# Moving three elementwise products of a 16-step recurrence between VectorE and GpSimd

## The chip, the cores and the metric

One Trainium2 chip, one core of it. The metric is the device time of one execution in microseconds; a lower one is better. TensorE, VectorE, ScalarE, GpSimd and the DMA queues of SyncE run their own instruction streams and wait for one another by semaphores.

## The reference

The program is two blocks of a gated network on x of 4 x 256 x 256 (batch, sequence, width). Each adds to x, times tanh of a gate, the result of one stage: a selective state-space model on a context of 4 x 256 x 128, a mixture of 8 experts, an attention with 32 heads on the same context, and a second mixture of experts, each behind a layer norm. Only the first stage is touched. Its core, for 256 channels e, 16 state components n and 256 positions t:

```
delta = softplus(dt_proj_w @ dt_lo + dt_proj_b)
step(state, (d_t, B_t, C_t, u_t)):
    dA    = exp(d_t[..., None] * A)
    state = state * dA + (d_t * u_t)[..., None] * B_t[:, None, :]
    y_t   = einsum('ben,bn->be', state, C_t)
y = (y + D * u) * silu(z)
```

## The kernel before, in words

Everything is in float32 except where the text says otherwise. Channels lie on the 128 partitions in two halves (e = 0 and 1), the 4 x 256 positions in one row of 1024 columns (TOK). The recurrence is not done position by position: for each of the 16 components n, one scan instruction of VectorE runs through the 1024 columns of a half (h = dA * h + dBu), and the sequences of the batch are kept apart by a very large delta in each first column, which makes dA zero there.

Before the loop, TensorE projects, VectorE does the short convolution (L269 and L272, beside GpSimd's preparation of angles for the attention, L915 to L928), and delta and du = delta * u are formed (L290 to L310).

The loop is `step` in `ssm_dve`, `ssm_pe`, `ssm_pool` and in the loop of `ssm_act`, 16 turns on each engine. In one turn n:
- TensorE spreads row n of B over all partitions into PSUM banks 0 and 1, and row n of C into banks 2 and 3 (`spread`, L388; the factors are bfloat16 in three parts), and adds hC of each half into the PSUM accumulators of y (`add_y`, L394, float32 through an identity matrix). All float32 passes of TensorE stand as several records.
- ScalarE forms dA of both halves by Exp (L492) and copies C from PSUM to SBUF (L496, c_sb, two buffers).
- VectorE multiplies du by B from PSUM for both halves (L318), scans both halves (L324), and multiplies the first half of h by C from PSUM (L329).
- GpSimd multiplies the second half of h by the copy of C (L444).

dA and h have room for their data as follows: dA has two buffers by the parity of n, dBu, h and hC have one for each half. So the scan of the second half waits until GpSimd has used the second half of h of the turn before (semaphore hC1), the first product with B until the scans of the turn before are over (semaphore scan), and a product with C until TensorE has added the last one (semaphore Y). The order on each engine is the order in the code.

After the loop VectorE multiplies the accumulators by silu(z) (L340), TensorE transposes (L431), VectorE adds to X (L344), and the next stage begins: its layer norm needs X, and its weights are loaded behind the transposes.

Of the kernel before, what the change touches and what calls it, by code (L numbers as in the profile page):

```python
# [7 lines left out]
ALU = mybir.AluOpType  # L8
# [6 lines left out]
P = 128  # L15
BATCH, SEQ, DM = 4, 256, 256
NT = BATCH * SEQ // P
TOK = BATCH * SEQ
# [48 lines left out]
def program(nc, a, out):  # L67
    ctx = ExitStack()
    with ctx:
# [6 lines left out]
        ps = ctx.enter_context(nc.psum_tensor("ps", [P, 8, 512], F32))  # L76
# [119 lines left out]
        def ln_act(act, n):  # L196
            for th in range(2):
                for c in range(2):
# [5 lines left out]
        sbs = Region()  # L204
# [21 lines left out]
        delta = sbs("delta", [P, 2, TOK])  # L226
        du = sbs("du", [P, 2, TOK])
        bc = sbs("bc", [96, 3, TOK])
        bc3 = sbs("bc3", [96, TOK], BF16)
        dA = sbh("dA", [P, 2, 2, TOK])  # L230
        dBu = sbs("dBu", [P, 2, TOK])
        h = sbh("h", [P, 2, TOK])
        c_sb = sbs("c_sb", [P, 2, TOK])
        hC = sbh("hC", [P, 2, TOK])
        sz = t_abs[:, :, :].rearrange("p e (b l) -> p e b l", b=BATCH)
        gy = t_exp

        names = ["wT", "wTc", "ctxT_ps", "ctxT", "xin_ps", "xpad", "conv", "u", "xdbl_ps",
                    "dt_lo", "bc_cp", "bc_r", "bc3", "dt_ps", "v", "abs", "exp", "plus", "log",
                    "delta", "du", "far", "na", "B", "C", "dA", "dBu", "scan", "Y", "sz", "gy",  # L240
                    "yT", "X1", "zero", "rows", "C_sb", "hC0", "hC1"]
        S = {n: sem("ssm_" + n) for n in names}

        def ssm_dve(dve):
# [66 lines left out]

            def step(n, s):
                psB = ps[:, 0:2, :].rearrange("p k n -> p (k n)")
                psC = ps[:, 2:4, :].rearrange("p k n -> p (k n)")
                dve.wait_ge(S["B"], n + 1)
                dve.wait_ge(S["scan"], 4 + 2 * n)
                for e in range(2):
                    nc.vector.tensor_tensor(dBu[:, e, :], du[:, e, :], psB, ALU.mult).then_inc(S["dBu"], 1)  # L318
                for e in range(2):
                    dve.wait_ge(S["dBu"], 2 * n + e + 1)  # L320
                    dve.wait_ge(S["dA"], 2 * n + e + 1)
                    if e:
                        dve.wait_ge(S["hC1"], n + 1)
                    nc.vector.tensor_tensor_scan(h[:, e, :], dA[:, s, e, :], dBu[:, e, :], 0.0,  # L324
                                                 ALU.mult, ALU.add).then_inc(S["scan"], 1)
                dve.wait_ge(S["C_sb"], n + 1)
                dve.wait_ge(S["scan"], 4 + 2 * n + 1)
                dve.wait_ge(S["Y"], 2 * n + 1)
                nc.vector.tensor_tensor(hC[:, 0, :], h[:, 0, :], psC, ALU.mult).then_inc(S["hC0"], 1)  # L329


            dve.sem_inc(S["scan"], 4)
            with dve.Fori(0, DS // 2) as i:
# [14 lines left out]
        def ssm_pe(pe):  # L348
            pe.wait_ge(ld_const, 16 * 4)
            pe.wait_ge(ld_ssm, 16 * SSM_LOADS)  # L350
            for e in range(2):
                nc.tensor.transpose(ps[:, 4, e * P:(e + 1) * P], in_w[:, e, :], ident[:, :])
                nc.tensor.transpose(ps[:, 5, e * 64:e * 64 + 40], x_w[:, e * P:(e + 1) * P], ident[0:40, 0:40])
                mm = nc.tensor.transpose(ps[0:DR, 6, e * P:(e + 1) * P], dt_w[:, e, :], ident[:, :])
            mm.then_inc(S["wT"], 1)
            pe.wait_ge(ld_ctx, 16)
            for th in range(2):
                for q in range(4):
                    mm = nc.tensor.transpose(ps[:, 2 + th, q * P:(q + 1) * P], ctx_in[:, 4 * th + q, :], ident[:, :])
                mm.then_inc(S["ctxT_ps"], 1)  # L360
            angles_pe(pe)

            pe.wait_ge(S["wTc"], 8)
            for e in range(2):
                for th in range(2):
                    if not e:
                        pe.wait_ge(S["ctxT"], th + 1)
                    nc.tensor.matmul(ps[:, 4 + 2 * e + th, :], in_wT[:, e * P:(e + 1) * P],
                                     ctxT[:, th * 512:(th + 1) * 512], start=True, stop=True).then_inc(S["xin_ps"], 1)

            pe.wait_ge(S["u"], 2)
            pe.wait_ge(T["red"], 1)
            for th in range(2):
                for k in range(2):
                    mm = nc.tensor.matmul(ps[0:96 + DR, th, :], x_wT[:, k, :], u[:, k, th * 512:(th + 1) * 512],
                                          start=(k == 0), stop=(k == 1))
                mm.then_inc(S["xdbl_ps"], 1)
            pe.wait_ge(S["dt_lo"], 2)
            for e in range(2):
                for th in range(2):  # L380
                    mm = nc.tensor.matmul(ps[:, 4 + 2 * e + th, :], dt_wT[:, e * P:(e + 1) * P],
                                          dt_lo[:, th * 512:(th + 1) * 512], start=True, stop=True)
                mm.then_inc(S["dt_ps"], 1)

            def spread(bank, row, done):

                for th in range(2):
                    mm = nc.tensor.matmul(ps[:, bank + th, :], rows_bf[:, row, :], bc3[:, th * 512:(th + 1) * 512],  # L388
                                          start=True, stop=True)
                mm.then_inc(done, 1)  # L390

            def add_y(e):
                for th in range(2):
                    mm = nc.tensor.matmul(ps[:, 4 + 2 * e + th, :], ident[:, :], hC[:, e, th * 512:(th + 1) * 512],  # L394
                                          start=False, stop=False, skip_group_check=True)
                mm.then_inc(S["Y"], 1)

            pe.wait_ge(S["bc3"], 3)
            pe.wait_ge(S["rows"], 1)
            spread(0, 0, S["B"])  # L400
            spread(2, DS, S["C"])

            pe.wait_ge(S["far"], 2)
            for e in range(2):
                for th in range(2):
                    mm = nc.tensor.matmul(ps[:, 4 + 2 * e + th, :], diag[:, e, :], u[:, e, th * 512:(th + 1) * 512],
                                          start=True, stop=False, skip_group_check=True)
                mm.then_inc(S["Y"], 1)

            def step(n, more=True):  # L410
                if more:
                    pe.wait_ge(S["dBu"], 2 * n + 2)
                    spread(0, n + 1, S["B"])
                pe.wait_ge(S["hC0"], n + 1)
                add_y(0)
                if more:
                    pe.wait_ge(S["C_sb"], n + 1)
                    spread(2, DS + n + 1, S["C"])
                pe.wait_ge(S["hC1"], n + 2)
                add_y(1)  # L420

            with pe.Fori(0, DS - 1) as n:
                step(n)
            step(DS - 1, more=False)
            for b in range(BATCH):
                for lh in range(2):
                    for e in range(2):
                        if b == 0 and lh == 0:
                            pe.wait_ge(S["gy"], e + 1)
                        at = b * SEQ + lh * P  # L430
                        mm = nc.tensor.transpose(ps[:, b, lh * 256 + e * P:lh * 256 + (e + 1) * P],  # L431
                                                 gy[:, e, at:at + P], ident[:, :])
                mm.then_inc(S["yT"], 1)

        def ssm_pool(pool):

            pool.sem_inc(S["hC1"], 1)
            with pool.Fori(0, DS // 2) as i:
                for s in range(2):
                    n = 2 * i + s  # L440
                    pool.wait_ge(S["C_sb"], n + 1)
                    pool.wait_ge(S["scan"], 4 + 2 * n + 2)
                    pool.wait_ge(S["Y"], 2 * n + 2)
                    nc.gpsimd.tensor_tensor(hC[:, 1, :], h[:, 1, :], c_sb[:, s, :], ALU.mult).then_inc(S["hC1"], 1)  # L444

        def ssm_act(act):

# [38 lines left out]
            act.wait_ge(S["far"], 2)  # L486
            with act.Fori(0, DS // 2) as i:
                for s in range(2):
                    for e in range(2):

                        act.wait_ge(S["scan"], 4 * i + 2 * s + e + 1)
                        nc.scalar.activation(dA[:, s, e, :], delta[:, e, :], ACT.Exp,  # L492
                                             scale=neg_a[:, e, bass.ds(2 * i + s, 1)]).then_inc(S["dA"], 1)
                    act.wait_ge(S["hC1"], 2 * i + s + 1)
                    act.wait_ge(S["C"], 2 * i + s + 1)
                    nc.scalar.copy(c_sb[:, s, :], ps[:, 2:4, :].rearrange("p k n -> p (k n)")).then_inc(S["C_sb"], 1)  # L496
# [1294 lines left out]
```

## Time and profile before

| | us |
|---|---|
| median of 3 runs | 844.25 (840.45 to 845.04) |
| the profiled execution's own time | 843.19 |
| its span in the profile | 841.4 |
| TensorE busy (matmul) | 676.4 (80%) |
| VectorE busy | 553.2 (66%) |
| ScalarE busy | 343.8 (41%) |
| GpSimd busy | 135.4 (16%) |

The shares are means over stages with different limits; the recurrence is the stretch from about 75 to 206 us. In the rows below, times of start are from the span's start; PE is TensorE's matmul, DVE is VectorE, ACT is ScalarE and POOL is GpSimd; the names arena and arena_high are the two large SBUF tensors in which the tiles of this stage lie, and ps is PSUM. In brackets stands how long the engine was idle before, and what ended the idle time. An instruction's duration contains whatever holds it up after it has been issued.

### The profile page before, as it was taken

How to read it: one execution, taken by the hardware profiler on the slowest of the kernel's cores; microseconds unless marked ns; L12 is line 12 of the kernel's file. 1: busy time of each engine (PE TensorE's matmuls, PEld its weight loads, DVE VectorE, ACT ScalarE, POOL GpSimd, SP SyncE). 2: the span in 40 equal slices, each digit the busy share in tenths (PEclk: the TensorE clock that was granted, in tenths of full speed). 3: DMA queues.
4: the chain of work that ended last, by engine and by line, in shares of the span. 5: the costliest groups of instructions: out<-in, count | busy, mean ns of one | idle time of the engine just before them, and what ended most of it. 6: DMA issues, size and time to landing. Idle time of an engine off the chain costs nothing.

```text
span 841.4 us, 10451 instructions
## 1 busy us (share of the span) xinstructions
PE 676.4 (80%) x3440; PEld 441.4 (52%) x3441; DVE 553.2 (66%) x934; ACT 343.8 (41%) x458; POOL 135.4 (16%) x100
## 2 busy tenths in 40 slices
PE   1453676686769999994989999999753999999993
PEld 1111232233558888884444344343442888888871
DVE  3479999996996565655656666762446565666534
ACT  1254443434433333430505444445022665566630
POOL 0811122221770000000000000000002222222110
PEclk9866989877869999996959999999855999999996
DMA  4100000000200111102000000000911931111104
GB/s 90 38 0 0 0 0 0 0 0 1 75 25 27 50 37 37 50 1 100 1 0 1 2 1 1 2 1 1 309 51 32 333 123 37 37 36 33 31 19 157
DMA packets 32187, 36.59 MB, mean 43 GB/s; under 512 B 6762, under 2 KB 28509, under 8 KB 32157
## 3 DMA queue, kind: packets, MB, share of 16 engines
q1 hardware_dynamic: 29948, 30.16, 11.2%
q0 software_dynamic: 2208, 6.03, 2.4%
q8 instruction: 18, 0.29, 0.1%
q14 instruction: 13, 0.10, 0.0%
HBM read 31.08 MB, written 5.11 MB: 43 GB/s over the span
## 4 chain that ended last, share of the span: by engine, by line
PE 70%; DVE 16%; issue 8%; DMA 2%; ACT 2%; SPq 1%; POOL 1%; DVEq 0%; ACTq 0%; POOLq 0%
PE ps L712 10%; PE ps L1545 10%; PE ps L1530 8%; PE ps L997 8%; PE ps L1021 6%; PE ps L724 6%; PE ps L394 4%; PE ps L1042 4%; PE ps L1539 2%; DVE arena_high L324 2%; DMA posT<-in_fside_BxSx 2%; PE ps L985 2%; DVE arena L269 2%; DVE xn L179 1%; PE ps L1053 1%
## 5 line engine op out<-in xcount | busy, mean ns | idle before, releaser
L997 PE MATMUL ps<-arena 32*128 32x512 f32 x256 | 105.8, 718 | 1.1 <-DVE arena L1171 1.0
L394 PE MATMUL ps<-arena_high,ident 128*128 128x512 f32 x128 | 74.8, 715 | 38.0 <-DVE arena_high L329 38.0
L1171 DVE TENSOR_REDUCE arena<-ps 128x2 f32<-128x512 f32 x128 | 83.2, 688 | 29.4 <-PE ps L997 28.4
L712 PE MATMUL ps<-xr,gu_r 128*128 128x512 f32 x384 | 95.2, 405 | 7.2 <-DVE gu_r L638 3.9
L1635 DVE TENSOR_TENSOR up_r<-arena,up_r 128x1024 fp32r<-128x1024 f32 x46 | 56.3, 1226 | 65.3 <-ACT up_r L1587 65.3
L1127 ACT ACTIVATE arena_high<-ps 128x1024 f32<-128x1024 f32 x64 | 63.0, 1022 | 68.4 <-PE ps L1026 68.4
L1545 PE MATMUL ps<-arena,arena_high 128*128 x368 | 85.0, 385 | 1.9 <-ACT arena_high L1597 1.9
L712 PEld LDWEIGHTS ps<-xr,gu_r 128*128 128x128 f32 x384 | 74.0, 196 | 23.3 <-DVE gu_r L638 3.9
L1545 PEld LDWEIGHTS ps<-arena,arena_high 128*128 128x128 f32 x368 | 69.3, 193 | 11.1 <-issue 2.1
L1530 PE MATMUL ps<-up_r,xt_r 128*128 128x512 f32 x276 | 71.1, 407 | 3.0 <-DVE xt_r L1638 3.0
L184 POOL TENSOR_TENSOR rstd<-vareps,minushalf 128x8 f32<-128x8 f32 x4 | 8.5, 2134 | 392.4 <-DVE vareps L174 392.4
L324 DVE TENSOR_TENSOR_SCAN arena_high<-arena_high,arena 128x1024 f32<-128x1024 f32 x32 | 71.4, 2271 | 0.0
L1021 PE MATMUL ps<-arena 32*128 32x512 f32 x256 | 69.1, 647 | 0.5 <-DVE arena L1189 0.5
L394 PEld LDWEIGHTS ps<-arena_high,ident 128*128 128x128 f32 x128 | 27.5, 225 | 70.4 <-DVE arena_high L329 46.3
L1530 PEld LDWEIGHTS ps<-up_r,xt_r 128*128 128x128 f32 x276 | 51.6, 194 | 13.8 <-DVE up_r L1635 2.3
L1587 ACT CAST up_r<-arena 128x1024 fp32r x46 | 48.3, 1052 | 15.0 <-DVEq L1433 15.0
L724 PE MATMUL ps<-d_r,h_r 128*128 128x256 f32 x384 | 50.9, 291 | 4.3 <-DVE h_r L673 4.3
L724 PEld LDWEIGHTS ps<-d_r,h_r 128*128 128x128 f32 x384 | 50.3, 199 | 5.8 <-DVE h_r L673 4.5
L1597 ACT ACTIVATE arena_high<-arena_high 128x512 f32<-128x512 f32 x46 | 28.3, 632 | 60.8 <-DVE arena_high L1649 60.8
L997 PEld LDWEIGHTS ps<-arena 32*128 32x128 f32 x256 | 34.9, 205 | 32.1 <-DVE arena L1171 25.7
L444 POOL TENSOR_TENSOR arena_high<-arena_high,arena 128x1024 f32<-128x1024 f32 x16 | 32.0, 1998 | 94.9 <-DVE arena_high L324 82.8
L496 ACT COPY arena<-ps 128x1024 f32<-128x1024 f32 x16 | 16.2, 1012 | 70.6 <-PE ps L388 70.6
(281 smaller groups left out, 1043.9 us busy)
## 6 DMA issues: line engine op xcount, KB each, us to landing
arena<-in_L_ffn_w SPq DMA_DIRECT2D x16, 1024.0 KB, 7.9
arena<-in_L_ffn_Wg SPq DMA_DIRECT2D x8, 256.0 KB, 2.9
arena<-in_L_ffn_Wu SPq DMA_DIRECT2D x8, 256.0 KB, 3.5
arena<-in_L_ffn_Wd SPq DMA_DIRECT2D x8, 256.0 KB, 2.7
X<-in_x SPq DMA_DIRECT2D x1, 1024.0 KB, 6.5
xn_d<-xn SPq DMA_DIRECT2D x1, 1024.0 KB, 4.5
xn<-y_d SPq DMA_DIRECT2D x2, 512.0 KB, 4.4
xnT<-y_d SPq DMA_DIRECT2D x2, 512.0 KB, 6.3
```

The lines of the kernel that those rows point to most:

```text
L324: nc.vector.tensor_tensor_scan(h[:, e, :], dA[:, s, e, :], dBu[:, e, :], 0.0, ALU.mult, ALU.add).then_inc(S["scan"], 1)
L394: mm = nc.tensor.matmul(ps[:, 4 + 2 * e + th, :], ident[:, :], hC[:, e, th * 512:(th + 1) * 512], start=False, stop=False, skip_group_chec ...
L712: mm = nc.tensor.matmul(ps[:, 2 * f + g, :], gu_r[:, slot, wp, g, c, f * P:(f + 1) * P], xr[:, xp, c, th * 512:(th + 1) * 512], start=(c = ...
L724: mm = nc.tensor.matmul(ps[:, 4 + 2 * th + t // 2, (t % 2) * 256:(t % 2) * 256 + 256], h_r[:, th, hp, f, t * P:(t + 1) * P], d_r[:, wp, f, :],
L997: nc.tensor.matmul(ps[:, ring_bank(n), :], group(qT, r)[:, un, q0:q0 + P], group(km, r)[:, un, b, 2 * jp:2 * jp + 2, :].rearrange("p j k - ...
L1021: nc.tensor.matmul(ps[:, 2 * (p % 2) + i, :], group(kT, r)[:, un, k0:k0 + P], group(qm, r)[:, un, b, 2 * jp:2 * jp + 2, :].rearrange("p j ...
L1127: nc.scalar.activation(probs[:, o % 2, kc, half, :, :, :].rearrange("p r j q -> p (r j q)"), ps[:, 2 * (p % 2):2 * (p % 2) + 2, :].rearran ...
L1171: v.tensor_reduce(out, ps[:, ring_bank(n), :].rearrange("p (j k) -> p j k", j=2), AX.X, ALU.max, negate=True).then_inc(T["ring"], 1)
L1530: mm = nc.tensor.matmul(ps[:, half, :], xt_r[:, x, c, :], up_r[:, w, c, half * 512:(half + 1) * 512], start=(k == 0), stop=(k == len(parts ...
L1545: mm = nc.tensor.matmul(ps[:, 4, 0:DM], h1[:, f, :], w_sb[:, bass.ds(e, 1), 1, f * DM:(f + 1) * DM].rearrange("p o n -> p (o n)"), start=( ...
L1587: nc.scalar.copy(up_r[:, 0, :, half * 512:(half + 1) * 512], up_weights(e, half)).then_inc(M["w_hi"], 1)
L1635: v.tensor_tensor(up_r[:, 1, :, at], up_weights(e, half), up_r[:, 0, :, at].bitcast(F32), ALU.subtract).then_inc(M["w_lo"], 1)
```

## The change

A tile b_sb (two buffers) and a semaphore B_sb are added; ScalarE copies B of each turn from PSUM to b_sb. GpSimd does the second half's product with B from that copy and both products with the copy of C; VectorE keeps the first half's product with B, still from PSUM, and both scans. The semaphore dBu is split in dBu0 and dBu1; the scans wait for hC of their half of the turn before; ScalarE's copy of B waits for hC0 of the turn before.

```diff
@@ ssm_dve, step
-                psC = ps[:, 2:4, :].rearrange("p k n -> p (k n)")
-                dve.wait_ge(S["B"], n + 1)
+                dve.wait_ge(S["B_sb"], n + 1)
                 dve.wait_ge(S["scan"], 4 + 2 * n)
+                nc.vector.tensor_tensor(dBu[:, 0, :], du[:, 0, :], psB, ALU.mult).then_inc(S["dBu0"], 1)
                 for e in range(2):
-                    nc.vector.tensor_tensor(dBu[:, e, :], du[:, e, :], psB, ALU.mult).then_inc(S["dBu"], 1)
-                for e in range(2):
-                    dve.wait_ge(S["dBu"], 2 * n + e + 1)
+                    dve.wait_ge(S[f"dBu{e}"], n + 1)
                     dve.wait_ge(S["dA"], 2 * n + e + 1)
-                    if e:
-                        dve.wait_ge(S["hC1"], n + 1)
+                    dve.wait_ge(S[f"hC{e}"], n + 1)
                     nc.vector.tensor_tensor_scan(h[:, e, :], dA[:, s, e, :], dBu[:, e, :], 0.0,
                                                  ALU.mult, ALU.add).then_inc(S["scan"], 1)
-                dve.wait_ge(S["C_sb"], n + 1)
-                dve.wait_ge(S["scan"], 4 + 2 * n + 1)
-                dve.wait_ge(S["Y"], 2 * n + 1)
-                nc.vector.tensor_tensor(hC[:, 0, :], h[:, 0, :], psC, ALU.mult).then_inc(S["hC0"], 1)
@@ ssm_pe, step
                 if more:
-                    pe.wait_ge(S["dBu"], 2 * n + 2)
+                    pe.wait_ge(S["dBu0"], n + 1)
+                    pe.wait_ge(S["B_sb"], n + 1)
                     spread(0, n + 1, S["B"])
-                pe.wait_ge(S["hC0"], n + 1)
+                pe.wait_ge(S["hC0"], n + 2)
                 add_y(0)
@@ ssm_pool
+            pool.sem_inc(S["hC0"], 1)
             pool.sem_inc(S["hC1"], 1)
             with pool.Fori(0, DS // 2) as i:
                 for s in range(2):
                     n = 2 * i + s
+                    pool.wait_ge(S["B_sb"], n + 1)
+                    pool.wait_ge(S["scan"], 4 + 2 * n)
+                    nc.gpsimd.tensor_tensor(dBu[:, 1, :], du[:, 1, :], b_sb[:, s, :], ALU.mult).then_inc(S["dBu1"], 1)
                     pool.wait_ge(S["C_sb"], n + 1)
-                    pool.wait_ge(S["scan"], 4 + 2 * n + 2)
-                    pool.wait_ge(S["Y"], 2 * n + 2)
-                    nc.gpsimd.tensor_tensor(hC[:, 1, :], h[:, 1, :], c_sb[:, s, :], ALU.mult).then_inc(S["hC1"], 1)
+                    for e in range(2):
+                        pool.wait_ge(S["scan"], 4 + 2 * n + e + 1)
+                        pool.wait_ge(S["Y"], 2 * n + e + 1)
+                        nc.gpsimd.tensor_tensor(hC[:, e, :], h[:, e, :], c_sb[:, s, :], ALU.mult).then_inc(S[f"hC{e}"], 1)
@@ ssm_act, loop
                 for s in range(2):
+                    act.wait_ge(S["hC0"], 2 * i + s + 1)
+                    act.wait_ge(S["B"], 2 * i + s + 1)
+                    nc.scalar.copy(b_sb[:, s, :], ps[:, 0:2, :].rearrange("p k n -> p (k n)")).then_inc(S["B_sb"], 1)
                     for e in range(2):
```

## Rows read from the trace of the kernel before

**Rows 1.** Busy time of each engine and granted clock, stretch of the recurrence.

```profile
core 0: us, PE busy (x) PEld busy (x) DVE busy (x) ACT busy (x) POOL busy (x), PEclk, DMA share, GB/s
74.60:206.00 131.40, 93.08 (x196) 36.21 (x196) 124.43 (x82) 56.10 (x54) 31.98 (x16) 0.85 0.00 0
```

**Rows 2.** Groups of instructions by line, same stretch: busy us, mean ns, idle before.

```profile
L394 PE MATMUL ps<-arena_high,ident 128*128 128x512 f32 x128 | 74.8, 715 | 38.0 <-DVE arena_high L329 38.0
L324 DVE TENSOR_TENSOR_SCAN arena_high<-arena_high,arena 128x1024 f32<-128x1024 f32 x32 | 71.4, 2271 | 0.0
L318 DVE TENSOR_TENSOR arena<-arena,ps 128x1024 f32<-128x1024 f32 x32 | 37.5, 1211 | 0.4 <-DVEq L332 0.4
L492 ACT ACTIVATE arena_high<-arena 128x1024 f32<-128x1024 f32 x32 | 35.0, 1143 | 2.7 <-DVEq L332 2.7
L444 POOL TENSOR_TENSOR arena_high<-arena_high,arena 128x1024 f32<-128x1024 f32 x16 | 32.0, 1998 | 94.9 <-DVE arena_high L324 82.8 <-PE ps L394 12.1
...
L329 DVE TENSOR_TENSOR arena_high<-arena_high,ps 128x1024 f32<-128x1024 f32 x16 | 19.1, 1192 | 0.0
L496 ACT COPY arena<-ps 128x1024 f32<-128x1024 f32 x16 | 16.2, 1012 | 70.6 <-PE ps L388 70.6
```

**Rows 3.** Order of time, VectorE and GpSimd in one turn: start us, us, engine, line.

```profile
108.36 4.46 DVE L324 TENSOR_TENSOR_SCAN arena_high<-arena_high,arena 128x1024 f32<-128x1024 f32 x2
...
112.75 1.19 DVE L329 TENSOR_TENSOR arena_high<-arena_high,ps 128x1024 f32<-128x1024 f32 x1
112.99 2.00 POOL L444 TENSOR_TENSOR arena_high<-arena_high,arena 128x1024 f32<-128x1024 f32 x1 [5.76 <-DVE arena_high L324]
113.86 2.34 DVE L318 TENSOR_TENSOR arena<-arena,ps 128x1024 f32<-128x1024 f32 x2
...
116.12 2.28 DVE L324 TENSOR_TENSOR_SCAN arena_high<-arena_high,arena 128x1024 f32<-128x1024 f32 x1
```

**Rows 4.** Order of time, VectorE and GpSimd outside the recurrence, where both are at work.

```profile
29.51 3.74 POOL L917 TENSOR_SCALAR arena<-arena 128x1024 f32<-128x1024 f32 x1
...
32.40 1.28 DVE L269 SCALAR_TENSOR_TENSOR arena<-arena 128x1024 f32<-128x1024 f32 x1
...
33.33 2.54 POOL L919 TENSOR_TENSOR arena<-arena 128x1024 f32<-128x1024 f32 x1
33.72 3.24 DVE L269 SCALAR_TENSOR_TENSOR arena<-arena 128x1024 f32<-128x1024 f32 x1
...
35.97 3.63 POOL L921 TENSOR_SCALAR arena<-arena 128x1024 f32<-128x1024 f32 x1
...
38.86 1.29 DVE L272 TENSOR_SCALAR arena<-arena 128x1024 f32<-128x1024 f32 x1
...
39.68 2.65 POOL L923 TENSOR_TENSOR arena<-arena 128x1024 f32<-128x1024 f32 x1
40.18 3.23 DVE L269 SCALAR_TENSOR_TENSOR arena<-arena 128x1024 f32<-128x1024 f32 x1
...
72.28 1.15 POOL L928 TENSOR_SCALAR arena<-arena 128x1024 f32<-128x1024 f32 x1 [27.96 <-ACT arena L884]
72.55 1.94 DVE L305 TENSOR_TENSOR arena<-arena 128x1024 f32<-128x1024 f32 x1
...
235.75 2.35 DVE L627 TENSOR_TENSOR xr<-xnT,xr 128x1024 fp32r<-128x1024 f32 x2
235.78 3.22 POOL L950 TENSOR_SCALAR arena<-arena,marks 128x1024 f32<-128x1024 f32 x1
```

**Rows 5.** Order of time, ScalarE's first instruction of the loop.

```profile
74.93 2.19 ACT L492 ACTIVATE arena_high<-arena 128x1024 f32<-128x1024 f32 x2 [2.73 <-DVEq L332]
```

**Rows 6.** Order of time, the end of the loop and the first instruction behind it.

```profile
198.09 1.19 DVE L329 TENSOR_TENSOR arena_high<-arena_high,ps 128x1024 f32<-128x1024 f32 x1
198.33 2.00 POOL L444 TENSOR_TENSOR arena_high<-arena_high,arena 128x1024 f32<-128x1024 f32 x1 [5.76 <-DVE arena_high L324]
...
199.33 6.44 PE L394 MATMUL ps<-arena_high,ident 128*128 128x512 f32 x8 [3.62 <-DVE arena_high L329]
...
205.81 2.36 DVE L340 TENSOR_TENSOR arena<-ps,arena 128x1024 f32<-128x1024 f32 x2 [6.53 <-PE ps L394]
```

More of the change, by code:

```diff
@@ L233, in program @@
         c_sb = sbs("c_sb", [P, 2, TOK])
+        b_sb = sbs("b_sb", [P, 2, TOK])
         hC = sbh("hC", [P, 2, TOK])
@@ L239, in program @@
                     "dt_lo", "bc_cp", "bc_r", "bc3", "dt_ps", "v", "abs", "exp", "plus", "log",
-                    "delta", "du", "far", "na", "B", "C", "dA", "dBu", "scan", "Y", "sz", "gy",
+                    "delta", "du", "far", "na", "B", "C", "dA", "dBu0", "dBu1", "B_sb", "scan", "Y", "sz", "gy",
                     "yT", "X1", "zero", "rows", "C_sb", "hC0", "hC1"]
```

## The prediction

> **What bounds the kernel now.** The change touches one loop, the recurrence over the 16 state components, so I first looked at the busy time of each engine in its stretch, 74.6 to 206.0 us [rows 1]. VectorE is busy 124.4 of 131.4 us, TensorE 93.1 at a mean granted clock of 0.85 (between its levels of 1.2 and 2.4 GHz), ScalarE 56.1 and GpSimd 32.0. VectorE carries the loop; the others have room in sum.
>
> Next I read the groups of the stretch by line [rows 2]: what one step costs VectorE is two products with B (1.21 us each alone), two scans (2.27 each) and one product with C (1.19). The order of time of one step [rows 3] shows these five back to back with no gap: scans start at 108.36 and again at 116.12, so a step is 7.76 us; from the product with C at 112.75 to the last one at 198.09 [rows 6] are eleven steps, also 7.76 each. Adjacent VectorE instructions overlap a little, so a pair of scans takes 4.46 and a pair of products 2.34. In the same rows GpSimd's one product (2.00 us) starts at 112.99, when the second scan is over, and ends at 114.99. It therefore lies wholly beside VectorE instructions that read one operand from PSUM (L329, L318) and never beside a scan. All 16 of them took 1.998 us on average [rows 2].
>
> Last I looked for places where GpSimd and VectorE work at once on operands that all lie in SBUF, because the change makes that the rule. Earlier in the same kernel there are some [rows 4]. GpSimd's product L919 is under way until 35.87; the L269 of VectorE that was issued at 33.72 takes 3.24 us instead of 1.28, and ends 1.09 us after L919 does. The next case is the same: L923 ends at 42.33, the L269 issued at 40.18 ends at 43.41, 1.08 later. And L305, two operands in SBUF, issued at 72.55 beside L928 (until 73.43), takes 1.94 and ends 1.06 later. The other way round, L919 was issued at 33.33 beside an L269 that ends at 33.68 and ended 2.19 after that; L923 waited for an L272 that ends at 40.15 and ended 2.18 after it. So whichever has begun runs to its end and the other does nothing until then. At 235.75 VectorE issued two such products in a row (2.35 together, undelayed), and GpSimd's L950 of 235.78 took 3.22: it did not get in between the two. One row speaks against it: L917 (29.51 to 33.25) and the L269 of 32.40 lie over each other and that L269 took 1.28. The Trainium skill (SBUF — State Buffer, Who interferes with whom) says that a VectorE instruction with two SBUF inputs contends with a GpSimd instruction that reads SBUF, and that the second one is blocked for the whole instruction. By that rule a scan, whose dA and dBu both lie in SBUF, would behave as L269 does, and the sum below would stand at its 10.64 us a step; these traces never have a scan beside a GpSimd instruction, so that no row here shows it.
>
> **The change part by part.** Removed from VectorE: the product of state and C (1.19) and one product with B (about 1.13, the pair's 2.34 less 1.21), 16 times each: 2.3 us a step, 37 us in all. If nothing else came, a step of VectorE would be 4.46 + 1.21 and a little, 5.7 us.
>
> Added on ScalarE: a copy of B, 1024 columns from PSUM; price that of the copy of C, 1.01 us [rows 2]. ScalarE then has 1.01 + 2.19 + 1.01 = 4.2 us a step, under any step length below. But the copy waits for the first half's product with C of the step before, and VectorE's remaining product with B waits for the copy: that is new on the path.
>
> Added on GpSimd: two products, so three a step of 2.00 us. Their lower bound is 1.99, upper the blocked form, 2.19 after VectorE's end [rows 4]. Between two GpSimd instructions lie 0.08 to 0.10 us (L917 ends 33.25, L919 starts 33.33; L919 ends 35.87, L921 starts 35.97), so 2.08 each in a row.
>
> Added on semaphores: dBu is split in two counters, and a few waits move. TensorE's spread of B now also waits for the copy; it is a step ahead of its use. TensorE's work is 93.1/16 = 5.8 us a step at the mean clock; were the clock at the lower level throughout, 5.8 x 0.85/0.5 = 9.9 by estimate. Queued behind its wait for the first half's product are the spread of C and the copy of C; from that product to the next step's they need some 3.3 (four passes at the low level, half of the 6.44 for eight of [rows 6]), about 1 for the spread and 1.01 for the copy: under 6 us and therefore off the path of a long step.
>
> Now the order within a step, from the end P of GpSimd's product with B. VectorE's first scan was issued and waits; it ends at P + 2.10 (2.27 less the 0.17 by which the three blocked instructions of [rows 4] were shorter than 1.23 to 1.28 once free, taken over for the scan). The second scan follows at once, + 2.19 (4.46 less 2.27); GpSimd's first product with C waits for the first scan, is issued 0.17 us behind it (as L444 is, 112.99 against a scan's end at 112.82), finds the second scan already running, and ends 2.19 after it: P + 6.48. GpSimd's second product: P + 8.56. Meanwhile ScalarE copies B (0.1 + 1.01) and VectorE multiplies (0.1 + 1.21), beside GpSimd as L318 does today, without loss; its scan is ready 2.45 us behind P + 6.48. GpSimd's next product with B, issued at 2.16 behind it, is 0.3 us earlier, takes its turn first and ends at P + 10.64. That is the step: 2.10 + 2.19 + 2.19 + 2.08 + 2.08 = 10.64 us. If the scan came first in that race, the same five instructions would still stand in one row, so the sum hardly moves.
>
> Start: ScalarE can begin at 74.93 [rows 5]; copy of B to 75.94, first GpSimd product 76.03 to 78.03, scans to 82.32, first product with C to 84.51. The sixteenth ends at 84.51 + 15 x 10.64 = 244.1; before, it ended at 198.09 + 1.19 = 199.28 [rows 6]. What follows is the same as now: eight passes of TensorE (6.44) and then L340, which starts 6.5 us behind that product; GpSimd's last product ends 2.1 behind it and TensorE is still at the first half then. So the tail shifts by 44.8 us. Everything behind the recurrence waits for its result, and nothing there changes. The profiled execution took 843.2 us (span 841.4); + 44.8 = 888.0. The median of the runs is 844.25, 1.06 above it; that makes 889.
>
> Bounds of the unknown price, a GpSimd product against a scan: from below, no hindrance at all (Rival A, 6.96 us a step). From above, every instruction pays its full length and each GpSimd one the blocked form: 2 x 2.27 + 3 x 2.19 = 11.1, +7 us. Were GpSimd's products to overlap the scans' ends by 0.1 each, with no gaps, 4.29 + 3 x 1.9 = 10.0, -10 us. I take the row of L269, the nearest in kind: same two operands in SBUF, same 1024 columns.
>
> **The rivals.**
> Rival A, scans and GpSimd don't hinder each other, so it comes out faster. Then GpSimd's first product with C runs beside the second scan, and the path is a ring: scan 2.27, 0.17, product 2.00, 0.1, copy of B 1.01, 0.1, product with B 1.21, 0.1: 6.96 us a step. GpSimd with 3 x 2.08 = 6.24 fits under it. The first product with C (the first scan starts at 75.94 + 0.1 + 1.21, about 77.3) would end at 77.3 + 2.27 + 0.17 + 2.0 = 81.7, the last at 81.7 + 15 x 6.96 = 186.1: 13.2 us earlier, 831 us. For it: L917 above, and that a scan takes twice the time for the same columns, so that it may leave room. Against it: five blocked cases. It decides as soon as a step is under 7.76.
>
> Rival B, the scan holds GpSimd up only as long as an ordinary product would (1.2 of its 2.27 us). A step would be 3 x 2.08 + 2 x 1.2 = 8.6 us; 82.5 + 15 x 8.6 = 211.5, +12.3, some 857 us. For it is only the scan's doubled time per column; against it that L269 and L305 wait for the end of the other instruction, not for single columns.
>
> Rival C, TensorE at its lower level bounds a short step (9.9 us by the estimate above). It changes nothing for a step of 10.64; it could take Rival A's gain away, and for this I keep that rival's chance small.
>
> **How the numbers follow.** Serial scans and GpSimd products: 0.86; A 0.08, of which some ends as no change; B 0.06. A measurement of this kernel can tell about 0.5% from no change, 4 us. The likeliest case alone spans 9.9 to 11.2 us a step, 877 to 898. A range of 876 to 899 leaves out A and B, 0.14, and a little of the main case. Faster 0.07, same 0.01, slower 0.92.
>
> **What would show each step.** Right: scans and GpSimd's products of the loop in one row in time, never two at work at once; a step near 10.6 us; L444's successors for the first half at about 4.1 us in the record (2.1 waiting), the first scan at over 3 us, the second at 2.2; VectorE's product with B still 1.21; the copies of B at 1.01; L340 near 250.6 us. Wrong: scans at 2.27 with GpSimd products of 2.0 inside them (Rival A), both stretched in part (Rival B), or a step whose end is a copy of B or a TensorE pass. A step under 7.8 us would overturn the forecast.

## The result and the profile after

The changed kernel takes 888.1 us (median; 883.1 to 889.4) against 843.5 before: 1.051 times the time, 95% interval 1.048 to 1.054. It is 44.6 us slower; 889 was forecast.

First the page of the changed kernel, its parts 1 and 4 (busy time by engine; the chain of waits that ended last):

```profile
PE 694.4 (78%) x3440; PEld 447.8 (51%) x3441; DVE 543.9 (61%) x902; ACT 359.8 (41%) x474; POOL 232.5 (26%) x132
...
PE 60%; DVE 21%; POOL 7%; issue 4%; ACT 4%; DMA 2%; SPq 1%; DVEq 0%; POOLq 0%; ACTq 0%
```

Of GpSimd's three products a step two are new, and one was its own before. VectorE's busy time fell by only 9 us although 32 instructions of some 37 us left it, and GpSimd's rose by 97 us for 32 new products that should cost 64. GpSimd is now 7% of the chain. The groups of the recurrence by line show where that is (L322 scans, L443 the products with C, L438 the product with B, L317 VectorE's product with B, L490 the copy of B, L387 TensorE's sums); [rows 2] has the same of before:

```profile
L322 DVE TENSOR_TENSOR_SCAN arena_high<-arena_high,arena 128x1024 f32<-128x1024 f32 x32 | 95.5, 3022 | 3.1 <-DVE arena L317 3.1
L443 POOL TENSOR_TENSOR arena_high<-arena_high,arena 128x1024 f32<-128x1024 f32 x32 | 92.3, 2903 | 36.9 <-DVE arena_high L322 36.9
L387 PE MATMUL ps<-arena_high,ident 128*128 128x512 f32 x128 | 89.9, 843 | 62.6 <-POOL arena_high L443 62.6
L438 POOL TENSOR_TENSOR arena<-arena 128x1024 f32<-128x1024 f32 x16 | 37.6, 2352 | 2.6 <-ACT arena L490 2.6
...
L317 DVE TENSOR_TENSOR arena<-arena,ps 128x1024 f32<-128x1024 f32 x16 | 19.6, 1222 | 45.9 <-ACT arena L490 45.9
L490 ACT COPY arena<-ps 128x1024 f32<-128x1024 f32 x16 | 16.2, 1013 | 81.6 <-POOL arena_high L443 79.0 <-DVE arena L309 2.7
```

The scans' mean rose from 2.27 to 3.02 us, the product with C on GpSimd from 2.00 to 2.90, while L317, with one operand in PSUM, kept its 1.22. One step in order of time shows how:

```profile
156.65 2.26 DVE L322 TENSOR_TENSOR_SCAN arena_high<-arena_high,arena 128x1024 f32<-128x1024 f32 x1
156.89 3.81 POOL L443 TENSOR_TENSOR arena_high<-arena_high,arena 128x1024 f32<-128x1024 f32 x1 [2.31 <-DVE arena_high L322]
...
160.66 2.00 POOL L443 TENSOR_TENSOR arena_high<-arena_high,arena 128x1024 f32<-128x1024 f32 x1
160.74 1.01 ACT L490 COPY arena<-ps 128x1024 f32<-128x1024 f32 x1 [5.15 <-POOL arena_high L443]
...
161.88 1.22 DVE L317 TENSOR_TENSOR arena<-arena,ps 128x1024 f32<-128x1024 f32 x1 [2.97 <-ACT arena L490]
...
162.62 2.35 POOL L438 TENSOR_TENSOR arena<-arena 128x1024 f32<-128x1024 f32 x1
...
163.29 3.83 DVE L322 TENSOR_TENSOR_SCAN arena_high<-arena_high,arena 128x1024 f32<-128x1024 f32 x1 [0.19 <-DVE arena L317]
```

Read the ends. The second scan ends at 158.91; GpSimd's product, under way since 156.89 by the record, ends 1.79 later (160.70). The next product ends at 162.66, the product with B at 164.97. The first scan of the next step, issued at 163.29, ends at 167.12, 2.15 after that. These five stand in one row and nothing else is in it. Steps are 10.39 us each (first scans at 152.90 and 163.29), except the first, 9.69; the mean of 15 is 10.34, against 7.76 before.

The end of the loop has the form of [rows 6]:

```profile
240.01 5.77 POOL L443 TENSOR_TENSOR arena_high<-arena_high,arena 128x1024 f32<-128x1024 f32 x2 [2.31 <-DVE arena_high L322]
...
243.88 6.55 PE L387 MATMUL ps<-arena_high,ident 128*128 128x512 f32 x8 [3.33 <-POOL arena_high L443]
...
250.46 2.36 DVE L333 TENSOR_TENSOR arena<-ps,arena 128x1024 f32<-128x1024 f32 x2 [8.43 <-PE ps L387]
```

From VectorE's last instruction ahead of the loop (a memset at 74.56 before, at 77.97 now) to the first behind it (205.81, 250.46) it is 131.25 us before and 172.49 now: the loop and its tail cost 41.2 us. Of the other 4 us by which the spans differ, 3.4 lie ahead of the loop, where nothing was changed. There TensorE's first use of a loaded table waits for a DMA, which came 3 us later in this execution (changed kernel, then kernel before):

```profile
26.50 3.78 PE L859 MATMUL ps<-posT,freq 2*128 2x512 f32 x4 [11.03 <-DMA posT<-in_fside_BxSx]
```

```profile
23.47 3.78 PE L857 MATMUL ps<-posT,freq 2*128 2x512 f32 x4 [7.76 <-DMA posT<-in_fside_BxSx]
```

That memset stands between 73.6 and 78.0 us in the profiles of all variants, so a single profile carries some 4 us that say nothing about the loop. For this reason I compare steps, and medians of several runs.

### The profile page after: what moved, and what is told of

The parts are those of the page before. It is cut to its first block, busy times and chain, and to the rows that moved or that the text cites. A ratio compares the mean times of both kernels' runs of the same rounds, so it can differ in the third digit from the quotient of the medians.

```text
span 886.7 us, 10515 instructions
## 1 busy us (share of the span) xinstructions
PE 694.4 (78%) x3440; PEld 447.8 (51%) x3441; DVE 543.9 (61%) x902; ACT 359.8 (41%) x474; POOL 232.5 (26%) x132
## 4 chain that ended last, share of the span: by engine, by line
PE 60%; DVE 21%; POOL 7%; issue 4%; ACT 4%; DMA 2%; SPq 1%; DVEq 0%; POOLq 0%; ACTq 0%
PE ps L714 10%; PE ps L1547 9%; PE ps L1532 7%; PE ps L999 7%; POOL arena_high L443 7%; DVE arena_high L322 7%; PE ps L1023 6%; PE ps L726 5%; PE ps L1044 3%; DVE arena L317 2%; PE ps L1541 2%; DMA posT<-in_fside_BxSx 2%; ACT arena L490 2%; PE ps L987 2%; DVE arena L270 1%
## 5 line engine op out<-in xcount | busy, mean ns | idle before, releaser
L387 PE MATMUL ps<-arena_high,ident 128*128 128x512 f32 x128 | 89.9, 843 | 62.6 <-POOL arena_high L443 62.6
L443 POOL TENSOR_TENSOR arena_high<-arena_high,arena 128x1024 f32<-128x1024 f32 x32 | 92.3, 2903 | 36.9 <-DVE arena_high L322 36.9
L322 DVE TENSOR_TENSOR_SCAN arena_high<-arena_high,arena 128x1024 f32<-128x1024 f32 x32 | 95.5, 3022 | 3.1 <-DVE arena L317 3.1
L387 PEld LDWEIGHTS ps<-arena_high,ident 128*128 128x128 f32 x128 | 32.2, 264 | 100.9 <-POOL arena_high L443 70.9
L490 ACT COPY arena<-ps 128x1024 f32<-128x1024 f32 x16 | 16.2, 1013 | 81.6 <-POOL arena_high L443 79.0
```

What stands on the lines that cost most here:

```text
L443: nc.gpsimd.tensor_tensor(hC[:, e, :], h[:, e, :], c_sb[:, s, :], ALU.mult).then_inc(S[f"hC{e}"], 1)
```

## The experiments

Theory: a VectorE scan with both operands in SBUF and a GpSimd instruction that reads SBUF run one after the other, each waiting for the whole of the other; a step is the sum of the five. Rivals: scans are not held up, and the new ring (scan, product with C, copy of B, product with B) or VectorE alone sets the step; or the two engines exclude each other whatever the operands. All times below are medians, beside the kernel before on the same chip (844.3 to 844.7; 845.9 for memset_at_first_scan and copy_at_first_scan). A step is the mean distance of the steady steps' first scans.

**One part of the change at a time: c_products_alone.**

```diff
 (kernel before)
-                nc.vector.tensor_tensor(hC[:, 0, :], h[:, 0, :], psC, ALU.mult).then_inc(S["hC0"], 1)
 ssm_pool:
+                    for e in range(2):
+                        pool.wait_ge(S["scan"], 4 + 2 * n + e + 1)
+                        pool.wait_ge(S["Y"], 2 * n + e + 1)
+                        nc.gpsimd.tensor_tensor(hC[:, e, :], h[:, e, :], c_sb[:, s, :], ALU.mult).then_inc(S[f"hC{e}"], 1)
```

> Only the first half's product with C goes to GpSimd; both products with B stay on VectorE and there is no copy of B. Theory (a scan and a GpSimd product run one after the other): behind the second scan stand GpSimd's two products with C (1.8 + 2.0 us as in the changed kernel's trace), then the two scans (2.15 + 2.18): 8.1 us a step against 7.76, so some 5 us slower than before, about 849; the second product holds the next first scan up, which shows at about 3.5 us. Rival (scans are not hindered): VectorE alone sets the step, 2.34 + 4.46 = 6.8 us, 15 us faster than before, about 829, all scans at 2.27.

Measured: 845.7 us, 1.004 times before (1.001 to 1.006), steps of 8.0 on average. VectorE was relieved of a 1.19 us product in each step and gained nothing. The steps are the theory's (8.1 expected; most lie at 7.9 to 8.2, the first at 6.8, one at 9.3 with 6.9 behind it), and most first scans take the 3.5 to 3.6 us in the record that it asks for; the time is 3 us below its 849. The rival's 829 is out.

**b_product_alone.**

```diff
 (kernel before)
+                dve.wait_ge(S["B_sb"], n + 1)
+                nc.vector.tensor_tensor(dBu[:, 0, :], du[:, 0, :], psB, ALU.mult).then_inc(S["dBu0"], 1)
 ssm_pool, ahead of its product with C:
+                    nc.gpsimd.tensor_tensor(dBu[:, 1, :], du[:, 1, :], b_sb[:, s, :], ALU.mult).then_inc(S["dBu1"], 1)
 ssm_act:
+                    act.wait_ge(S["scan"], 4 * i + 2 * s + 2)
+                    act.wait_ge(S["B"], 2 * i + s + 1)
+                    nc.scalar.copy(b_sb[:, s, :], ps[:, 0:2, :].rearrange("p k n -> p (k n)")).then_inc(S["B_sb"], 1)
```

> Only the second half's product with B goes to GpSimd, with the copy of B (which here waits for the scans of two steps before, not for a product); both products with C stay where they were before. Theory: GpSimd's product with C and then its product with B (2.0 + 2.35) are done before the first scan gets its turn, then 2.15 + 2.18: 8.6 to 8.9 us a step, 14 to 18 us slower than before, 858 to 862. Rival (scans are not hindered): 1.19 + 1.21 + 4.46, 6.8 us a step, 829.

Measured: 860.5 us (1.021; 1.018 to 1.024), a step of 8.79, as the theory has it. The two parts cost 1.4 and 16.2 us alone and 44.6 together. My reading is that each fits partly beside VectorE's products from PSUM and both together don't: with both parts VectorE has only one such product left in a step.

**Is the copy of B on the path: early_copy.**

```diff
 (changed kernel, ssm_act)
-                    act.wait_ge(S["hC0"], 2 * i + s + 1)
+                    act.wait_ge(S["scan"], 4 * i + 2 * s + 2)
```

> The changed kernel, but the copy of B waits for the scans of two steps before in place of the first product with C of the step before, so it is ready early. Theory: two scans and three GpSimd products share one path, their sum stays 10.4 us a step whatever the order: the same as the changed kernel within 5 us, 883 to 893. Rival (the ring scan, product, copy of B, product with B sets the step): the copy's 1.1 us leave the ring, 10.4 becomes 9.3, 17 us faster than the changed kernel, 871.

Measured: 889.1 us, steps of 10.55 in another order. The ring is no bound: VectorE's 2.97 us of idle time before L317 were worth nothing. Here the scan is ready sooner and comes in between GpSimd's products:

```profile
151.02 2.00 POOL L443 TENSOR_TENSOR arena_high<-arena_high,arena 128x1024 f32<-128x1024 f32 x1 [2.31 <-DVE arena_high L322]
...
152.31 2.86 DVE L322 TENSOR_TENSOR_SCAN arena_high<-arena_high,arena 128x1024 f32<-128x1024 f32 x1 [0.19 <-DVE arena L317]
152.98 4.33 POOL L438 TENSOR_TENSOR arena<-arena 128x1024 f32<-128x1024 f32 x1
```

The scan ends at 155.17, 2.15 after the first product; the next product ends at 157.31, 2.14 after the scan. Another order, and within 0.16 us the same sum.

**half_c_products** (half of each product with C left out).

```diff
 (changed kernel, ssm_pool)
-                        nc.gpsimd.tensor_tensor(hC[:, e, :], h[:, e, :], c_sb[:, s, :], ALU.mult)
+                        nc.gpsimd.tensor_tensor(hC[:, e, 0:512], h[:, e, 0:512], c_sb[:, s, 0:512], ALU.mult)
```

> The changed kernel, but GpSimd's two products with C are done for 512 of the 1024 columns; the other half of each is left out (TensorE adds what stood there). Theory (all five in one row): each product is shorter by about 1.0 us and the step by 2.0, 10.4 becomes 8.4, 31 us faster than the changed kernel, 857. Rival (only the first product is in the ring that sets the step): 1.0 us a step, 16 us faster, 872.

Measured: 861.3 us, a step of 8.80, between the two figures and nearer to the theory's. The row of five was to be 8.4:

```profile
154.48 3.96 POOL L443 TENSOR_TENSOR arena_high<-arena_high,arena 128x512 f32<-128x512 f32 x2 [2.31 <-DVE arena_high L322]
...
158.60 2.37 POOL L438 TENSOR_TENSOR arena<-arena 128x1024 f32<-128x1024 f32 x1 [0.16 <-ACT arena L490]
```

Two things make the 0.4 us between 8.4 and 8.80. Half of a product saves 0.9 us and not the 1.0 that I took, so the row is 8.6. And the two half products end only as the copy of B ends (158.44); GpSimd now waits 0.16 us for the copy, as it never did in the steady steps of the changed kernel. So the copy is the next thing on the path once the products are short.

**The operand moved out of SBUF: first_scan_from_psum.**

```diff
 (changed kernel, ssm_dve; TensorE's next spread of B waits for this scan)
-                nc.vector.tensor_tensor(dBu[:, 0, :], du[:, 0, :], psB, ALU.mult).then_inc(S["dBu0"], 1)
+                nc.vector.tensor_tensor(psB, du[:, 0, :], psB, ALU.mult).then_inc(S["dBu0"], 1)
-                    nc.vector.tensor_tensor_scan(h[:, e, :], dA[:, s, e, :], dBu[:, e, :], 0.0,
+                    nc.vector.tensor_tensor_scan(h[:, e, :], dA[:, s, e, :], dBu[:, e, :] if e else psB, 0.0,
```

> The changed kernel, but VectorE writes its product with B back to PSUM in place and the first half's scan reads that operand there: it has one operand in SBUF, the second half's scan still has two. TensorE spreads the next B behind the first scan. Theory (what holds the two up is a second SBUF operand of VectorE against GpSimd's reads): the first scan takes 2.27 us beside GpSimd's product with B instead of 3.83; the step becomes 8.8 us against 10.4, 24 us faster than the changed kernel, 864. Rival (a scan and a GpSimd product never run together, whatever the operands): the same as the changed kernel, 888.

Measured: 860.5 us (1.021; 1.016 to 1.026), a step of 8.86 in place of 10.39. In order of time:

```profile
155.57 2.36 POOL L437 TENSOR_TENSOR arena<-arena 128x1024 f32<-128x1024 f32 x1
...
156.25 2.29 DVE L322 TENSOR_TENSOR_SCAN arena_high<-arena_high,ps 128x1024 f32<-128x1024 f32 x1 [0.19 <-DVE ps L317]
...
158.45 2.26 DVE L322 TENSOR_TENSOR_SCAN arena_high<-arena_high,arena 128x1024 f32<-128x1024 f32 x1
158.69 5.77 POOL L442 TENSOR_TENSOR arena_high<-arena_high,arena 128x1024 f32<-128x1024 f32 x2 [0.77 <-DVE arena_high L322]
```

The scan from PSUM runs beside GpSimd's product and takes 2.29; the scan from SBUF still makes the product behind it wait. That rules out that the engines exclude each other whatever the operands.

**A version built on this: one_scan_free.**

```diff
 (kernel before, ssm_dve; psB is in banks 0, 1 or 2, 3 by the parity of n)
+                nc.vector.tensor_tensor(dBu[:, 1, :], du[:, 1, :], psB, ALU.mult).then_inc(S["dBu"], 1)
+                nc.vector.tensor_tensor(psB, du[:, 0, :], psB, ALU.mult).then_inc(S["dBu"], 1)
+                for k, e in enumerate((1, 0)):
...
+                    nc.vector.tensor_tensor_scan(h[:, e, :], dA[:, s, e, :], dBu[:, e, :] if e else psB, 0.0,
 ssm_pe: C(n + 1) behind the scans of n, B(n + 2) behind the copy of C(n + 1), into the same banks
 ssm_pool: both products with C, the second half's first
```

> A new order: both products with B on VectorE, the first half's in PSUM in place; the second half's scan (two SBUF operands) first, then the first half's with one SBUF operand; both products with C on GpSimd, the one beside that scan and the other beside VectorE's products with B. The PSUM banks of B and C change places every step. Theory: no GpSimd product meets a two-operand scan, all scans at 2.27, products at 2.0, a step is VectorE's 2.34 + 4.46 = 6.8 us and the tail is some 2 us shorter: 827 to 830, 15 us faster than before. Rival 1 (TensorE at its lower clock level, 8.9 us of work a step, bounds it): 835 to 860. Rival 2 (scans are held up whatever the operands): 849 as when the products with C were moved alone.

Measured: 822.0 us, 0.974 times before (0.972 to 0.976), faster than both kernels and 5 us below the range that I expected. A step is 6.62 and not 6.8, since the pair of products and the pair of scans overlap at their ends too, by some 0.08 us each time, which 2.34 + 4.46 leaves out; over 15 steps that is half of the 5:

```profile
156.60 2.28 DVE L322 TENSOR_TENSOR_SCAN arena_high<-arena_high,arena 128x1024 f32<-128x1024 f32 x1
...
158.80 2.25 DVE L322 TENSOR_TENSOR_SCAN arena_high<-arena_high,ps 128x1024 f32<-128x1024 f32 x1
159.04 2.00 POOL L444 TENSOR_TENSOR arena_high<-arena_high,arena 128x1024 f32<-128x1024 f32 x1 [2.45 <-DVE arena_high L322]
...
160.97 1.19 DVE L316 TENSOR_TENSOR arena<-arena,ps 128x1024 f32<-128x1024 f32 x1
161.21 2.00 POOL L444 TENSOR_TENSOR arena_high<-arena_high,arena 128x1024 f32<-128x1024 f32 x1 [0.18 <-DVE arena_high L322]
```

Both products with C take 2.00, one beside the scan from PSUM, the other beside the PSUM products; VectorE has no gap. Rival 1 did not come either: the granted clock was 0.94 in this loop, between 76 and 180 us.

**same_order_two_sbuf**, the control of the last one.

```diff
 (one_scan_free)
-                nc.vector.tensor_tensor(psB, du[:, 0, :], psB, ALU.mult)
+                dve.wait_ge(S["scan"], 4 + 2 * n)
+                nc.vector.tensor_tensor(dBu[:, 0, :], du[:, 0, :], psB, ALU.mult)
-                    ... dBu[:, e, :] if e else psB, 0.0,
+                    ... dBu[:, e, :], 0.0,
```

> The same order as one_scan_free, with the same banks, but both scans read both operands from SBUF (VectorE's product of the first half waits for the scan that still reads its buffer). Theory: GpSimd's product with C of the second half meets the second scan and waits for it, and the other one meets the next step's scan; 1.8 + 2.0 + 2.15 + 2.18 = 8.1 us a step against 6.8, about 843, 20 us slower than one_scan_free. Rival (the new order brings the gain, not the operand in PSUM): within 4 us of one_scan_free, 822.

Measured: 850.8 us, 8 above the 843 expected; the step is 8.08 where 8.1 was expected:

```profile
153.19 5.77 POOL L445 TENSOR_TENSOR arena_high<-arena_high,arena 128x1024 f32<-128x1024 f32 x2 [2.31 <-PE ps L389]
...
157.38 5.91 DVE L323 TENSOR_TENSOR_SCAN arena_high<-arena_high,arena 128x1024 f32<-128x1024 f32 x2
```

The two products take 5.77 us together and the two scans 5.91, where one_scan_free has 2.00 for each product and 4.45 for the scans (156.60 to 161.05): they wait for one another again. The place of one operand is worth 1.46 us a step; from the memset ahead of the loop to the first instruction behind it the two differ by 23.7 of the 29 us, and the other 5 lie outside the loop and are not explained. The order alone brings nothing: the control is 6 us slower than the kernel before. An earlier form of it, same_order_no_psum, gave no time: it lacked the wait for the scan, so that VectorE's product could write over dBu while the scan still read it.

**How long does one hold the other: memset_beside_scan** (the products with C are replaced, y leaves the state out).

```diff
 (changed kernel, ssm_pool)
+                        nc.gpsimd.tensor_tensor(hC[:, e, 0:1], h[:, e, 0:1], c_sb[:, s, 0:1], ALU.mult)
+                        nc.gpsimd.memset(hC[:, e, 1:TOK], 0.0).then_inc(S[f"hC{e}"], 1)
```

> The changed kernel, but GpSimd's two products with C are replaced by a product of one column and a memset of the other 1023: almost all of their work writes SBUF and reads nothing; y leaves the state out. Theory with the reads as the point of contact: the memset beside the second scan takes its 0.95 us or so and the scan 2.27, while the first scan is still held up by the product with B: a step of 2.35 + 2.15 + 2.2 and at most a copy of B and a product with B, 7 to 9 us, 830 to 865 us. Rival (any GpSimd instruction waits for a scan): the first memset ends only behind the second scan, 2.5 to 3 us in the record.

Measured: 859.4 us, one run; a step of 8.78. It did not test what it was meant to, since the one-column product ahead of the memset was itself held up, which tells more:

```profile
151.92 2.26 DVE L322 TENSOR_TENSOR_SCAN arena_high<-arena_high,arena 128x1024 f32<-128x1024 f32 x1
152.16 2.01 POOL L443 TENSOR_TENSOR arena_high<-arena_high,arena 128x1 f32<-128x1 f32 x1 [2.31 <-DVE arena_high L322]
154.10 0.94 POOL L444 MEMSET arena_high<- 128x1023 f32 x1
155.01 0.18 POOL L443 TENSOR_TENSOR arena_high<-arena_high,arena 128x1 f32<-128x1 f32 x1
```

A product of one column takes 0.18 us when free and 2.01 when a scan is under way: both end at 154.2. The scan holds it off to its end, not column by column.

**memset_at_first_scan** and **copy_at_first_scan**: one more GpSimd instruction behind its product with B.

```diff
 (changed kernel, ssm_pool, behind the product with B)
+                    nc.gpsimd.memset(bc[:, 0, :], 0.0)                # memset_at_first_scan
+                    nc.gpsimd.tensor_copy(bc[:, 0, :], bc[:, 2, :])   # copy_at_first_scan
```

> The changed kernel with an extra GpSimd memset of 96 x 1024 to an unused tile right behind its product with B, at the moment when the first scan gets its turn. It waits for nothing else. Theory with the reads as the point of contact: it runs beside the scan, 0.7 to 1 us in the record, the scan is not longer than before (3.8), and the step stays 10.39, since GpSimd was idle there for 2.3 us: 888. Rival (a scan keeps out every GpSimd instruction): the memset takes over 4 us in the record and GpSimd's product with C starts later, 895 or more.

Measured: 885.8 us; the scan's pair takes the 6.01 us that it takes without the memset, and the memset 0.95 inside it:

```profile
160.35 6.01 DVE L322 TENSOR_TENSOR_SCAN arena_high<-arena_high,arena 128x1024 f32<-128x1024 f32 x2 [0.19 <-DVE arena L317]
161.97 0.95 POOL L439 MEMSET arena<- 96x1024 f32 x1
```

> As memset_at_first_scan, but the extra instruction is a copy of 96 x 1024 that reads one unused SBUF tile and writes another. Theory: it reads SBUF, so it waits for the scan that is in front, and since the second scan follows at once, for that too: 4.5 to 5.2 us in the record, and the step is some 0.6 to 1 us longer, 11.0 to 11.4, 897 to 904. Rival (only a GpSimd instruction with two inputs is held up): about 1 us in the record, 888.

Measured: 904.4 us. The time is at the end of what I expected, the way there is another: the copy was not held up (1.03 us), it and the product with C behind it went ahead of the scan, here the second half's.

```profile
162.63 1.03 POOL L439 COPY arena<-arena 96x1024 f32<-96x1024 f32 x1
162.87 4.89 DVE L322 TENSOR_TENSOR_SCAN arena_high<-arena_high,arena 128x1024 f32<-128x1024 f32 x1 [2.33 <-POOL arena L438]
163.62 1.99 POOL L444 TENSOR_TENSOR arena_high<-arena_high,arena 128x1024 f32<-128x1024 f32 x1
```

The scan waits for both and ends 2.15 after the product (167.76). A step is 11.52 where at most 11.4 was expected: the order is that of early_copy, and its 10.55 and one more copy (0.98) are again the sum. Because the copy never stood behind a scan, no run shows whether a scan holds up a GpSimd instruction with one input. Why the scan, issued at 162.87, did not get in ahead of the product of 163.62, when in early_copy it got in ahead of one, I did not find.

**operands_swapped**: why the product with B takes 2.35 us and those with C 2.00.

```diff
 (changed kernel, ssm_pool)
-                    nc.gpsimd.tensor_tensor(dBu[:, 1, :], du[:, 1, :], b_sb[:, s, :], ALU.mult)
+                    nc.gpsimd.tensor_tensor(dBu[:, 1, :], b_sb[:, s, :], du[:, 1, :], ALU.mult)
```

> The changed kernel, but GpSimd's product with B takes the copy of B as its first operand and du as its second. It took 2.35 us where the products with C take 1.99. If the order of the operands makes that, it becomes 2.0 and the kernel some 5 us faster, 883; if it lies in where the operands or the result stand in SBUF, 2.35 again and 888.

Measured: 886.5 us, the product again 2.352. The order of the operands is not it. That the place of the tensors is (all three in one large tensor, or two of them in the other) remains open.

## Why the prediction was right

**The mechanism** was the step with 0.86: scans and GpSimd's products in one row. The order of time shows it, first_scan_from_psum and one_scan_free with its control same_order_two_sbuf show that the scan's second SBUF operand is what makes it, and the one-column product that it lasts to the scan's end. Rival A (831) and Rival B (857, a scan that holds GpSimd only as long as an ordinary product) are out: the one-column product ended with the scan. The Trainium skill's rule (SBUF — State Buffer, Who interferes with whom), under which the second instruction is fully blocked for the whole of the first, agrees with that row, 2.01 us instead of 0.18; what it says of GpSimd instructions that only write agrees with the memset's 0.95 us beside a scan. The row that spoke against it, L917 beside the L269 of 32.40 [rows 4], remains unexplained, and so does a further L269 that the prediction left out: it runs from 36.99 to 38.94, inside the L921 of 35.97 to 39.60. And [rows 4] hold a case that the prediction counted without saying that it is of another kind: L272, by which it has L923 held up, reads one tensor of SBUF, not two.

**The terms of the sum** were each a little off and mostly cancelled. Forecast and measured: first scan behind the product 2.10, 2.15; second scan 2.19, 2.18; first product with C 2.19, 1.79; second 2.08, 1.96; product with B 2.08, 2.31. The sum 10.64 came out as 10.39. The mis-sized terms are GpSimd's: I took the 2.19 of L919 in [rows 4] for a product with C and L444's 2.00 [rows 2] for the product with B. It is the other way round: L919 is of the slower kind, like the product with B, and a product that was waiting saves 0.2 us of its own length, where a scan saves 0.1 (2.27 to 2.15).

**The race** for the place behind the second product with C went as forecast: the product with B issued at 162.62, the scan ready at 163.29, 0.67 us later (0.3 forecast).

**The time.** Forecast for loop and tail were 44.8 us, measured between the two fixed points 41.2: 15 steps of 0.25 less. The medians differ by 44.6, but over runs that spread by 6 us, and operands_swapped, with the same steps, stands 41.9 above its own kernel before. With 41.2 or 41.9 the time would be some 885.5 to 886. That 889 was hit within 1 us is therefore in part chance; within 4 us is what the argument earned. The first instruction behind the loop, at 250.46 for a forecast 250.6, is luck too: the loop began 3.4 us later than forecast and was shorter by about as much.

**What was hidden** stayed hidden: the copy of B took 1.01 us, delayed VectorE's product to 2.97 us behind its own last work, and cost nothing (early_copy). TensorE's granted clock was 0.79 between 77.97 and 250.46 us, and its passes were off the path until the tail, where eight took 6.55 us (6.44 before). Rival C had nothing to bound.

## What to carry to other kernels

In this loop, moving products from VectorE to GpSimd relieved VectorE only where the VectorE instruction beside them had one operand in PSUM. Before counting free time on GpSimd, list what VectorE runs in that time, and where its operands lie: a VectorE scan or product that reads two SBUF operands and a GpSimd product that reads SBUF are added up, not overlaid. That one SBUF operand is always harmless is not shown: L923 ended 2.18 us behind L272 [rows 4], as the held-up products do. If a product must be read by such an instruction, leaving it in PSUM can be worth more than moving work: here 29 us, 24 of them in the loop, and 22 us against the kernel before.

## What was not expected of the hardware

- An instruction of either engine that waits for the other is shorter by 0.1 to 0.2 us once free than one that doesn't wait: scan 2.15 for 2.27, product with C 1.79 for 2.00.
- Two GpSimd products of the same shape differ by where their tensors lie or by something that goes with it: 2.35 against 2.00 us, in all of the variants that have both. Their order of operands has no part in it.
- Which of two waiting engines goes first isn't fixed by who was issued first: in early_copy the scan issued at 152.31 went ahead of the product of 152.98, in copy_at_first_scan the scan of 162.87 stayed behind the product of 163.62.
- The denser loop of one_scan_free was granted a clock of 0.94 where the kernel before had 0.85 [rows 1] and the changed one 0.79.
